# A four-layer graph network on one core: two small steps of three layer normalisations move from GpSimd to VectorE

### What is the reference?

```python
def _layernorm(x, axis=-1, eps=1e-05):
    m = jnp.mean(x, axis=axis, keepdims=True)
    v = jnp.var(x, axis=axis, keepdims=True)
    return (x - m) / jnp.sqrt(v + eps)

h = jnp.maximum(_layernorm(x, axis=-1), 0.0)
x = x + _L0_gnn_ref(h, ...)      # graph attention with additive edge scores
h = jnp.maximum(_layernorm(x, axis=-1), 0.0)
x = x + _L1_gnn_ref(h, adj, ...) # attention with 8 heads
h = jnp.maximum(_layernorm(x, axis=-1), 0.0)
x = x + _L2_gnn_ref(h, ...)      # gated recurrent unit, 3 steps
h = jnp.maximum(_layernorm(x, axis=-1), 0.0)
x = x + _L3_gnn_ref(h, adj, ...) # graph convolution
```

### What does the change do?

In the first three layers, VectorE now adds eps to the variance and negates the mean, in two `tensor_scalar` instructions right behind the four `bn_aggr` of a group, after a wait on its own moments. Both go into a new tile `shifted`, of two rows of four columns, and count up a new semaphore. GpSimd's four instructions become two: the power, and the product of negative mean and reciprocal deviation. The counts on `rstd_step` go from four to two for each group. The convolution layer's helpers are not touched.

```diff
-                self.var_eps = sb(f"{name}_var_eps", [P, GROUP])
+                self.shifted = sb(f"{name}_shifted", [P, 2, GROUP])
...
+                self.shift_ready = sem(f"{name}_shift_ready")
...
             def moments(norm, at):
                 dve.wait_ge(norm.stats_ready, (at.index + 1) * GROUP)
                 if at.from_group(1):
-                    dve.wait_ge(norm.rstd_step, at.index * 4)
+                    dve.wait_ge(norm.rstd_step, at.index * 2)
                 settle(dve, s)
                 for b in range(GROUP):
                     dve.bn_aggr(norm.moments[:, b, :], norm.stats[:, b, :]).then_inc(norm.moments_ready, 1)
+                dve.wait_ge(norm.moments_ready, (at.index + 1) * GROUP)
+                settle(dve, s)
+                dve.tensor_scalar(norm.shifted[:, 0, :], norm.moments[:, :, 1], LN_EPS, None, ALU.add).then_inc(norm.shift_ready, 1)
+                dve.tensor_scalar(norm.shifted[:, 1, :], norm.moments[:, :, 0], -1.0, None, ALU.mult).then_inc(norm.shift_ready, 1)
...
             def rstd(norm, at):
-                pool.wait_ge(norm.moments_ready, (at.index + 1) * GROUP)
-                pool.tensor_tensor(norm.var_eps[:], norm.moments[:, :, 1], k.eps[:], ALU.add).then_inc(norm.rstd_step, 1)
-                pool.wait_ge(norm.rstd_step, at.index * 4 + 1)
+                pool.wait_ge(norm.shift_ready, (at.index + 1) * 2)
                 if at.from_group(1):
                     pool.wait_ge(norm.full_ready, at.index * GROUP)
-                pool.tensor_tensor(norm.rstd[:], norm.var_eps[:], k.minus_half[:], ALU.pow).then_inc(norm.rstd_step, 1)
-                pool.tensor_tensor(norm.neg_mean[:], norm.moments[:, :, 0], k.minus_one[:], ALU.mult).then_inc(norm.rstd_step, 1)
-                pool.wait_ge(norm.rstd_step, at.index * 4 + 3)
-                pool.tensor_tensor(norm.neg_mean[:], norm.neg_mean[:], norm.rstd[:], ALU.mult).then_inc(norm.rstd_step, 1)
+                pool.tensor_tensor(norm.rstd[:], norm.shifted[:, 0, :], k.minus_half[:], ALU.pow).then_inc(norm.rstd_step, 1)
+                pool.wait_ge(norm.rstd_step, at.index * 2 + 1)
+                pool.tensor_tensor(norm.neg_mean[:], norm.shifted[:, 1, :], norm.rstd[:], ALU.mult).then_inc(norm.rstd_step, 1)
...
             def normalise(norm, at, full=full):
-                act.wait_ge(norm.rstd_step, (at.index + 1) * 4)
+                act.wait_ge(norm.rstd_step, (at.index + 1) * 2)
```

### Where does the old version spend its time?

The page is one execution under the profiler, slowest core; times in us unless marked ns, Lnnn a source line. Parts: engine busy times, 40 slices in busy tenths (PEclk is TensorE's granted clock), DMA queues, the critical chain, the costliest instruction groups (busy, mean ns, idle before and its releaser), DMA issues. The chain is left out here.

```text
span 1318.1 us, 29785 instructions
## 1 busy us (share of the span) xinstructions
PE 1158.7 (88%) x10214; PEld 689.3 (52%) x10214; DVE 919.9 (70%) x2743; ACT 937.8 (71%) x1931; POOL 876.9 (67%) x843
## 2 busy tenths in 40 slices
PE   2577679999998999999999999999999999965676
PEld 1445445565655555555555555555555454433565
DVE  7987566787875677686868686867566664523997
ACT  4788676878786878778787878787777764533664
POOL 3855355777777777758777878676765674533785
PEclk9888798999999999999999999999999999987899
DMA  7356535454455454636282636344443432110123
GB/s 230 96 97 113 97 69 101 85 99 88 90 96 87 72 100 73 109 48 137 49 126 53 116 55 111 59 96 76 86 82 68 77 73 37 33 33 0 50 94 112
DMA packets 372627, 111.16 MB, mean 84 GB/s; under 512 B 352128, under 2 KB 372352, under 8 KB 372480
## 3 DMA queue, kind: packets, MB, share of 16 engines
q1 hardware_dynamic: 372480, 109.29, 42.5%
HBM read 12.79 MB, written 8.39 MB: 16 GB/s over the span
## 5 line engine op out<-in xcount | busy, mean ns | idle before, releaser
L61 PE MATMUL mid_gate_ps<-mid_aT,w_split 128*128 128x512 f16 x1152 | 258.2, 380 | 2.9 <-ACT mid_r L1284 2.1
L1071 POOL TENSOR_TENSOR mid_prob<-mid_score,mid_prob 128x512 f16<-128x512 f32 x128 | 165.7, 1315 | 26.6 <-ACT mid_prob L1324 26.6
L61 PEld LDWEIGHTS mid_gate_ps<-mid_aT,w_split 128*128 128x128 f16 x1152 | 109.5, 98 | 137.7 <-ACT mid_r L1284 7.5
L1032 POOL TENSOR_TENSOR mid_rh<-mid_r,mid_rh 128x512 f16<-128x512 f32 x96 | 109.7, 1164 | 102.9 <-ACT mid_rh L1290 102.9
L1315 ACT ACTIVATE mid_score<-mid_score,mid_row_min 128x128 f32<-128x128 f32 x512 | 162.2, 395 | 2.3 <-DVE mid_row_min L778 2.3
L1021 POOL TENSOR_TENSOR mid_new<-mid_new,mid_h 128x512 f32<-128x512 f32 x96 | 121.5, 1282 | 34.5 <-ACT mid_new L1269 34.2
L778 DVE CUSTOM_DVE_ANT_0 mid_score<-mid_side_ps,mask_bias 128x128 f32<-128x128 f32 x512 | 113.9, 285 | 42.5 <-issue 21.0
L1026 POOL TENSOR_TENSOR mid_hT<-mid_h,mid_hT 128x512 f16<-128x512 f32 x64 | 72.7, 1157 | 93.6 <-ACT mid_hT L1279 93.6
L61 PE MATMUL mid_a_ps<-mid_aT,w_split 128*128 128x512 f16 x576 | 132.4, 380 | 2.9 <-DVE x_res L767 2.9
L61 PE MATMUL mid_gate_ps<-mid_hT,w_split 128*128 128x512 f16 x576 | 134.9, 385 | 0.0
L61 PE MATMUL mid_a_ps<-mid_rh,w_split 128*128 128x512 f16 x576 | 132.3, 380 | 0.4 <-POOL mid_rh L1032 0.3
(11 more groups left out here) (168 smaller groups left out, 2635.3 us busy)
## 6 DMA issues: line engine op xcount, KB each, us to landing
x_res<-in_x SPq DMA_DIRECT2D x16, 512.0 KB, 4.3
out<-x_res SPq DMA_DIRECT2D x16, 512.0 KB, 2.9
setup_raw<-in_weights SPq DMA_DIRECT2D x1, 2304.0 KB, 12.3
setup_raw<-in_weights SPq DMA_DIRECT2D x1, 1024.0 KB, 7.6
mid_probT<-mid_prob SPq DMA_TRANSPOSE x64, 4.5
mid_mixedT<-mid_mixed_split SPq DMA_TRANSPOSE x64, 2.8
setup_rows<-in_rows SPq DMA_DIRECT2D x1, 512.0 KB, 5.6
mid_rows<-mid_hT SPq DMA_TRANSPOSE x32, 4.0
```

The source lines that it names most:

```text
L61: last = pe.matmul(out, stationary(a, c), moving(b, c), start=start and c == 0 and n == 0, stop=stop and c == chunks - 1 and n == len(PART ...
L1032: pool.tensor_tensor(rh[:, LO, c, :], r[:, c, :], rh[:, HI, c, :], ALU.subtract).then_inc(rh_lo, 1)
L1071: pool.tensor_tensor(prob[x.parity][:, LO, heads(h), :], score[x.parity][:, heads(h), :], prob[x.parity][:, HI, heads(h), :], ALU.subtract ...
```

### How long did it take before?

| | |
|---|---|
| median of 3 runs | 1316.51 us (1316.04 to 1319.6) |
| profiled execution, its own time | 1320.0 us |
| its span | 1318.1 us |
| mean granted TensorE clock | 0.957 |
| PE busy | 1158.7 us (88%) |
| DVE busy | 919.9 us (70%) |
| ACT busy | 937.8 us (71%) |
| POOL busy | 876.9 us (67%) |

### Faster or slower?

The edit hardly moved the run time (+0.44%).

The changed kernel takes 1324.01 us (median of 6 runs, 1322.88 to 1326.5), the kernel before 1318.42 us (median of 6, 1316.04 to 1322.23). The ratio is 1.0044, with a 95% interval from 1.0026 to 1.0062: slower, outside the forecast range of 1311 to 1322 us. The forecast started from the first three runs of the kernel before, whose median was 1316.51 us; over six runs it is 1.9 us higher, so the change itself cost 5.6 us where +1 us was forecast.

The account below looks back on a forecast made before the run. The prediction took TensorE's own work to bound 431 to 1087 us, with VectorE busiest in the opening. Terms of 0 between 165 and 1087 us, +1 us in the opening and 0 for convolution gave 1317.5 us, range 1311 to 1322.

Parts of the forecast that it names:

- VectorE's term: Each of 48 normalisations gives VectorE two instructions of about 170 ns plus an estimated 0.15 us wait: 24 us.
- Nothing of it on the path between 165 and 1087 us: Between 165 and 1087 us, little of GpSimd's saved or VectorE's added work reaches TensorE's path; sum 0 there.
- GpSimd's relief: Between 165 and 1087 us, GpSimd's shorter work returns 1 to 2 us at most; longer masking waits cost about as much.
- The opening costs +1 us: First 165 us, VectorE busiest: +2 us visible from 5.5 us new work, about -1 us from shorter moments-to-scale chains.
- GpSimd loses 0.7 us a normalisation: GpSimd drops two instructions in each of 48 normalisations, some 0.7 us together, at most about 33 us of work.
- The range's lower end, from earlier transposes: State's low halves and DMAs leave 0.7 us earlier per body, helping opening and drain: 1311 us; over 0.3% faster, chance 0.22.

### Why was the prediction wrong?

It forecast 1317.5 us, within 1311 to 1322; the change took the kernel from 1318.4 to 1324.0 us, a ratio of 1.0044 (1.0026 to 1.0062). Of the 6.5 us between forecast and measurement, 1.9 are the kernel before, which came out slower over six runs than over the three that the forecast started from. The rest is the change: 5.6 us against +1 us.

The main cause: the two tensor_scalar instructions that VectorE gained wait for whatever GpSimd instruction is running. With VectorE's two instructions alone, and GpSimd's work untouched, the kernel took 1.0079 (1.0050 to 1.0108) of the time before. With two bn_aggr of 165 ns in their place, behind the same wait, it took 1.0001 (0.9989 to 1.0013). Place, number and the wait ahead of them are the same; what differs is how long they take beside GpSimd: up to 1.27 us for four columns and 39.3 us in all, against at most 0.18 us and 12.0 us in all. The long ones, 39 of 96, each ended 24 to 29 ns after a GpSimd instruction did. What the swap can't tell apart is VectorE waiting for GpSimd and a tensor_scalar holding up GpSimd in its turn.

Point by point:

- *VectorE's term: two instructions of about 170 ns and 0.15 us of wait, 24 us in all.* This is the step that failed. The 170 ns came from a tensor_scalar of the same shape at another place, which is 169 to 171 ns in all its 16 instances there, and GpSimd was running nothing at any of them. In their new places the two take 38.1 us for 48 normalisations, 397 ns each on average (38.1 / 96), and VectorE's busy time grew by 43.9 us; the instructions that blend candidate and update gate, which the change did not touch, account for 10.8 us of that. A duration measured beside an idle GpSimd was carried to places where GpSimd is at work: in the changed kernel 72 of the 96 began while it was running an instruction.
- *Nothing of it on the path between 165 and 1087 us.* Wrong. The stretch of the recurrent step in which the edge layer is normalised took 20.18 us in each body and now takes 20.8 to 21.3 us, 7.7 us in nine bodies. A TensorE that is 98% busy has little slack: from 165 to 1090 us its waits for ScalarE's reset gate grew from 1.2 to 6.8 us, those for ScalarE's candidate from 6.7 to 12.5 us, and those for VectorE's row minima from 8.4 to 12.4 us. Which late instruction of VectorE each of them goes back to was not followed.
- *GpSimd's relief gives back 1 to 2 us there.* The direction was wrong for this stretch. With GpSimd's two instructions taken out and nothing added to VectorE (a kernel that leaves out eps and the minus sign), the same stretch grew by 6.0 us. GpSimd's next instruction, which makes the first state, starts 0.6 to 1.2 us earlier. It meets VectorE's four instructions of 0.68 us around the state update, and two of them wait for it and take 1.64 us, where before only the last did. Over the whole kernel that half was neutral, 0.9993 (0.9974 to 1.0012). When two short instructions of GpSimd were put back ahead of that one in the changed kernel, the stretch fell by 3.7 us, but the kernel did not get faster: 1.0059 (1.0038 to 1.0080).
- *The opening costs +1 us.* With the change in the opening alone the ratio was 1.0013 (0.9999 to 1.0027), which is +1.7 us of 1318.6 and agrees within its interval; that interval also holds no change at all. Single traces can't say more: three kernels with the same opening instructions reached the second step's candidate at 228.3, 230.2 and 233.3 us.
- *GpSimd loses 0.7 us a normalisation, at most 33 us.* Its busy time fell by 29.9 us.
- *The range's lower end, from earlier transposes*, did not come about.

The page "SBUF — State Buffer" of the Trainium skill, section "Who interferes with whom", says that VectorE and GpSimd share a pair of SBUF ports, that a tensor_scalar can enter a mode that takes the pair, and that whichever instruction is issued second is blocked until the other ends. This case's traces agree: the tensor_scalar that started 0.02 us behind a GpSimd instruction of 1.25 us took 1.27 us. The same section of the Trainium skill says that a VectorE instruction with two SBUF inputs contends with a GpSimd instruction that reads SBUF, and one with a single SBUF input outside those modes does not. The traces agree here too: the pair of state updates took 3.21 us where 1.3 us is its time undisturbed, and bn_aggr kept to 184 ns or less throughout.

What stays open. Of the 0.79% that VectorE's two instructions cost by themselves, about 10 us, the one trace of that kernel places 4.1 us in the edge layer's stretch. The time up to the second step's candidate is 3.7 us longer in it, the other stretches of the same nine bodies 1.5 us longer, and what follows 1.4 us shorter. The first of these is no more than what traces with equal opening instructions differ by (5.0 us). So the whole loss is shown to hang on the kind of instruction, but not where most of it falls.

One place that carries part of TensorE's waits was not explained. Twice, some 140 us apart, between 410 and 422 us and between 551 and 562 us, TensorE stands still ahead of the same matmul, `mid_a_ps<-adjT,mid_rows`: 2.4 and 2.2 us before, 4.9 and 4.9 us in the changed kernel, 5.1 and 3.7 us with VectorE's two instructions alone, 3.3 and 3.4 us with bn_aggr in their place. In the changed kernel no engine computes anything from 412 to 415 us. With only GpSimd's two instructions taken out, which cost nothing, it was 3.2 and 4.8 us, so this stop by itself does not tell the slower kernels from the others.

With the edge layer put back and the change kept for the other two normalisations, the kernel still took 1.0038 (1.0022 to 1.0055), though that stretch was 20.2 us again. So the other two, whose tensor_scalar instructions took 26.6 us in that kernel's trace, cost something as well; that trace, of a run of 1320.25 us where the median was 1324.12, does not show at which place. Whether GpSimd's relief made the changed kernel (1.0044) better than one with VectorE's two instructions alone (1.0079) is not settled, since the intervals meet.

### What carries over to other kernels?

Before work goes from GpSimd to VectorE, look at which GpSimd instruction will be running at the new place: a VectorE tensor_scalar on a few columns costs its own 0.17 us or the rest of that instruction, here up to 1.3 us, and the trace books this as busy time. So take min and max of an instruction, not only its mean, and price the new one at the place where it goes; an instruction of a kind whose maximum stays near its minimum, as bn_aggr here, is the one to put beside a busy GpSimd. And a relieved engine starts its next work sooner: check what that meets on the other engine, and judge by the whole kernel, since one stretch moved by 3.7 us here without the time following.

### What did the runs show of the hardware?

- A tensor_scalar over 128x4 float32 took 155 to 1295 ns in one trace, by what GpSimd was at, and those over 200 ns ended 23 to 30 ns behind a GpSimd instruction; bn_aggr over 128x6, at the same places, took 148 to 184 ns.
- Who starts first decides about a microsecond: a state update that began 0.09 us ahead of GpSimd's instruction ran in 0.68 us, and one that began 0.51 us behind it took 1.64 us.
- The pattern repeated from body to body: with VectorE's two instructions alone, the wait fell on bodies 2, 4 and 6 (21.55 or 21.56 us each) and spared 1, 3, 5, 7, 8 and 9 (20.17 or 20.18 us each).
